# Early loads in one queue, and unread matrix products around the first turning

### What is the reference?

```python
e = jnp.stack([tbl_0[ids[:, 0]], ..., tbl_38[ids[:, 38]]], axis=1)     # 512 x 39 x 16
x1 = relu(einsum('bhd,bmd,shm->bsd', e,  e, W1) + b1)                  # s = 128
x2 = relu(einsum('bhd,bmd,shm->bsd', x1, e, W2) + b2)                  # s = 128
z  = concatenate([x1.sum(-1), x2.sum(-1), dense_ctx], axis=1)
y  = relu(relu(z @ W_top1 + b_top1) @ W_top2 + b_top2) @ W_top3
```

### What was edited?

All early loads go out on one queue, the ids first, and all W2 loads after the first part's rows have landed. The first three W2 subtractions move between the products of the first layer. TensorE runs 11 products of 512 columns, which nothing reads, ahead of the first turning, 8 within it (one after every second product), 4 behind it and 2 after the first row copies. A copy of one element is put at the head of ScalarE's work. Constants and the new semaphore are left out here.

```diff
-WARM = (0, 0, 0)
+WARM = (11, 4, 2)
+TURN_WARM = 2
+LOADS_EARLY = 0
+W2_LOW_AT = (3, 4, 5)
...
             sp.dma_start(ids_sb[:], ids.rearrange("p (k n) -> p k n", k=2)).then_inc(ids_in, 16)
+            sp.dma_start(select_raw[:], select).then_inc(select_in, 16)
+            sp.dma_start(fold_sb[:], fold).then_inc(fold_in, 16)
+            sp.dma_start(w1_fwd_sb[:], w1_fwd).then_inc(w1_in, 16)
+            sp.dma_start(w1_bwd_sb[:], w1_bwd).then_inc(w1_in, 16)
             for n in range(GROUPS):
-                if n == EARLY:
+                if n == LOADS_EARLY:
                     sp.wait_ge(gathered[0], 16 * FH[0])
...
-            for n in range(EARLY):
-                w2_low_piece(n)
             set_apart(0)
             x_low_part(0)
             for j in range(L1_TILES):
                 product(0, j)
+                if j in W2_LOW_AT:
+                    w2_low_piece(W2_LOW_AT.index(j))
                 if j == APART1_AT:
                     set_apart(1)
...
-            act.dma_start(select_raw[:], select).then_inc(select_in, 16)
-            act.dma_start(w1_fwd_sb[:], w1_fwd).then_inc(w1_in, 16)
-            act.dma_start(w1_bwd_sb[:], w1_bwd).then_inc(w1_in, 16)
-            act.dma_start(fold_sb[:], fold).then_inc(fold_in, 16)
...
-            for n in range(EARLY):
-                w2_high_piece(n)
+            act.wait_ge(zero_set, 1)
+            nc.scalar.copy(act_first[:], zero[:])
             x_high_part(0)
             first_factor(0)
-            for n in range(EARLY, GROUPS):
+            for n in range(GROUPS):
                 w2_high_piece(n)
...
                     last = nc.tensor.matmul(turned(c)[:, d * E[c]:(d + 1) * E[c]], emb_apart[:, c, :, d],
                                             fold_sb[:, FOLD[E[c]]], start=True, stop=True)
+                    if c == 0 and d % TURN_WARM == 0:
+                        keep_warm(1)
...
-                    nc.tensor.matmul(spare_bank[:, 0:P], w2_raw[:, 0:P], w2_raw[:, 0:P], start=True, stop=True)
-
-            pe.wait_ge(w2_in[0], 16)
+                    nc.tensor.matmul(spare_bank, select_sb[:, 0:P], select_sb[:, 0:BANK], start=True, stop=True)
+
+            pe.wait_ge(select_ready, 1)
             keep_warm(WARM[0])
```

### What does the profiler show before the change?

One profiled execution on the slowest core, in us unless ns is written; L12 is line 12 of the kernel. 1 busy time (PEld: TensorE's weight loads), 2 busy tenths in 40 slices (PEclk: granted clock), 3 DMA queues, 4 the chain that ended last, 5 costly groups with the idle time before them and its releaser, 6 DMA issues.

```text
span 122.9 us, 1625 instructions; the slowest of 8 cores (119.2 to 122.9 us)
## 1 busy us (share of the span) xinstructions
PE 96.3 (78%) x470; PEld 76.0 (62%) x470; DVE 79.7 (65%) x219; ACT 56.8 (46%) x188; POOL 70.7 (58%) x65
## 2 busy tenths in 40 slices
PE   0000076999809997999999999879999999996793
PEld 0000075888507875798656777558888888885691
DVE  2100914365175989989897366399998799896201
ACT  0422216622643156336972734937776887730000
POOL 0078108617732879965484775693888979980000
PEclk9999999999996899999999999999999999998555
DMA  1994199500000011290000000000000000000000
GB/s 37 268 244 140 20 256 247 88 3 11 5 3 5 1 8 5 23 317 20 0 0 0 0 0 3 0 0 0 8 0 0 3 0 0 0 0 0 0 0 0
DMA packets 4423, 5.26 MB, mean 43 GB/s; under 512 B 1564, under 2 KB 2652, under 8 KB 4415
## 3 DMA queue, kind: packets, MB, share of 16 engines
q1 hardware_dynamic: 3254, 3.73, 11.5%
q10 hardware_dynamic: 521, 1.28, 3.5%
q0 software_dynamic: 640, 0.17, 2.1%
HBM read 5.17 MB, written 0.00 MB: 42 GB/s over the span
## 4 chain that ended last, share of the span: by engine, by line
PE 66%; DVE 18%; DMA 8%; issue 5%; ACT 1%; ACTq 1%; DVEq 0%
PE banks L645 14%; PE banks L641 13%; PE banks L642 12%; PE banks L601 11%; DMA w_bwd_sb<-in_w_bwd 8%; DVE acc L420 5%; PE banks L576 5%; PE banks L591 3%; PE banks L727 3%; DVE w_low L361 2%; DVE emb_apart L370 2%; DVE prod L388 2%; PE banks L654 2%; PE banks L719 2%; DVE x_low L399 1%
## 5 line engine op out<-in xcount | busy, mean ns | idle before, releaser
L335 POOL TENSOR_TENSOR part<-part,scaled 128x512 f32<-128x512 f32 (+1 forms) x34 | 44.1, 1298 | 20.2 <-ACT scaled L537 17.3
L537 ACT ACTIVATE scaled<-banks,x 128x128 f32<-128x128 f32 x133 | 37.1, 375 | 23.5 <-PE banks L645 22.6
L420 DVE SCALAR_TENSOR_TENSOR acc<-banks,x,acc 128x128 f32<-128x128 f32 x131 | 36.1, 341 | 3.9 <-PE banks L645 3.9
L641 PE MATMUL banks<-w_high,x_high 128*128 128x512 f32 (+1 forms) x80 | 32.7, 408 | 0.5 <-ACT x_high L524 0.5
L645 PE MATMUL banks<-w_high,x_low 128*128 128x512 f32 (+1 forms) x80 | 31.7, 396 | 0.8 <-DVE x_low L399 0.8
L642 PE MATMUL banks<-w_low,x_high 128*128 128x512 f32 (+1 forms) x80 | 31.5, 393 | 0.0
L313 POOL DMA_INDIRECT emb<-in_tables,rows_sb x20 | 19.7, 987 | 13.4 <-PE banks L576 5.6
L601 PE MATMUL banks<-prod,w_sb 117*128 117x256 f32 (+1 forms) x42 | 17.9, 518 | 4.6 <-DVE prod L388 4.4
L576 PE MATMUL banks<-fold_sb,emb_apart 128*40 128x16 f32 (+1 forms) x96 | 7.4, 229 | 15.7 <-DVE emb_apart L370 15.6
L641 PEld LDWEIGHTS banks<-w_high,x_high 128*128 128x128 f32 x80 | 15.3, 192 | 5.3 <-issue 1.2
L645 PEld LDWEIGHTS banks<-w_high,x_low 128*128 128x128 f32 x80 | 15.2, 190 | 4.5 <-DVE x_low L399 1.2
(11 more groups left out here) (43 smaller groups left out, 65.1 us busy)
## 6 DMA issues: line engine op xcount, KB each, us to landing
w_raw<-in_w SPq DMA_DIRECT2D x9, 256.0 KB, 4.3
wt_z_sb<-in_wt_z SPq DMA_DIRECT2D x1, 512.0 KB
wt_sb<-in_wt SPq DMA_DIRECT2D x1, 512.0 KB
w_fwd_sb<-in_w_fwd ACTq DMA_DIRECT2D x1, 409.5 KB
w_bwd_sb<-in_w_bwd ACTq DMA_DIRECT2D x1, 409.5 KB
select_raw<-in_select ACTq DMA_DIRECT2D x1, 396.5 KB
emb<-in_tables,rows_sb POOLq DMA_INDIRECT x20
w_raw<-in_w SPq DMA_DIRECT2D x1, 192.0 KB
```

Source lines behind the costliest of these rows:

```text
L335: nc.gpsimd.tensor_tensor(part[:, t, 0:width], part[:, t, 0:width], scaled[:, (n - 1) % SCALED_RING, 0:width], ALU.add).then_inc(part_adde ...
L420: nc.vector.scalar_tensor_tensor(acc[:, odd, t, :], src, scalar, b2_rep[:] if opens and k == 0 else acc[:, odd, t, :], ALU.mult, ALU.add). ...
L537: last = nc.scalar.mul(dst[:, k * S:(k + 1) * S], l2_dst(bank)[:, k * S:(k + 1) * S], x0[:, t, m:m + 1])
L641: nc.tensor.matmul(dst, x1_high[:, tile], w2_high[:, cols], start=True, stop=False)
```

### How long did it take before?

| | before |
|---|---|
| time, median of three runs | 124.83 us |
| time of the profiled execution | 124.65 us |
| its span on the slowest core (core 5) | 122.9 us |
| spans of the eight cores | 119.2 to 122.9 us |
| busy: TensorE / VectorE / GpSimd / ScalarE | 96.3 / 79.7 / 70.7 / 56.8 us |
| chain that ended last, TensorE's share | 66% |
| chain, VectorE's and DMA's share | 18% and 8% |

### Faster or slower?

The edit cost 2.4% of the run time.

The change makes the kernel slower. The median of four runs is 129.42 us (127.53 to 129.74) beside 124.89 us for the kernel before (124.72 to 125.39), and the ratio is 1.0245 with a 95% interval of 1.0152 to 1.0338. The ratio leaves out the runs in which the cores of one die were slower than the others, and so stands for about 128 us (1.0245 times 124.89); the profiled execution took 127.53 us.

A forecast was written before the change was run, and what follows sets the result against it. It took the stretch up to turning, then the second gathers' 7.56 us, as the bound. 2.5 us earlier turning less 2.2 us for eight products plus 0.1 us gave about 0.4 us off: 124.4 us, range 122.8 to 125.9.

The forecast's parts named there:

- turning starts 2.5 us earlier: First part's turning: ids about 1.6 us earlier plus a W2 subtraction taken off VectorE, about 0.9 us, start it some 2.5 us earlier.
- 0.1 us is gained behind it: After turning: second gathers take 7.56 us regardless of clock; second turning started only some 0.2 us after its rows; gain 0.1 us.
- the price of a product inside the turning: Eight 512-column products inside the first turning, 0.23 us each at high clock, 0.43 us at low: 1.8 to 3.4 us.
- Mostly the high clock: Eight unread products inside the first turning run mostly at TensorE's high clock, so 2.2 us was taken for them.
- Earlier rows: First part's gathers: one queue with ids first brings them forward about 1.6 us; removing a VectorE subtraction saves about 0.9 us.
- A faster first layer brings little more: Behind the first turning: second gathers set the pace for 7.56 us; moved subtractions, 2.05 us of VectorE, fall in waiting time.
- The other side that I named: First turning: TensorE idles, eight products cost 3.4 us at low clock, gathers gain 1.6 us; 125.8 us; slower by over 0.2%: 0.33.
- the 0.9 us of the subtraction: Before the first mask: VectorE's last W2 subtraction delays taking up the landed rows; taking it off saves about 0.9 us.

### Why was the prediction wrong?

The prediction was 124.4 us, 0.4 us faster, from three steps: turning starts 2.5 us earlier, eight unread products inside it cost 2.2 us, and 0.1 us is gained behind it. Measured on the slowest cores they are 3.2 us earlier, 5.6 us more, and about 0.7 us lost.

**The main cause.** The eight 512-column products between the turning products make turning last 8.0 us instead of 2.4 us, and the second part's gathers wait for its end: they start at 20.59 us instead of 18.22 us, although turning starts 3.2 us earlier. With these eight alone taken out the kernel took 123.52 us, 1.5% under the kernel before, where the whole change took about 2.4% more. With the same eight moved behind the turning it took 124.66 us. With all 25 unread products and the old loads it took 132.45 us, in a single run.

**The step that failed: the price of a product inside the turning.** I took 0.23 us for each at TensorE's high clock and 0.43 us at its low one, 1.8 to 3.4 us for eight, and put breaking the turning at nothing. Those prices were read from 512-column products that stand in a row. Between small products the same product cost 0.51 us, and 0.82 us once the clock had fallen. Cut to 64 columns it still cost 0.44 us at the low clock: about half of the price is the break, not the columns. What the break consists of stays open; a change of weights alone it is not, as the 512-column products in a row load other weights each time too. The Trainium skill bears on this: "TensorE: Matmul & The Clock Gate", section "Single matmul latency", puts a single bf16 product of N columns at about (219 + N)/1.2 ns at the low clock. For 512 columns that is an estimate of 0.61 us, where one in a row took 0.43 us here. The trace agrees in kind; its 0.82 us is larger, and the measurement decides.

**"Mostly the high clock" failed too.** From the two prices I had taken 2.2 us for the eight. Windows of the changed kernel, slowest core (the stretch and its length in us, busy time and count of TensorE, its weight loads, VectorE, ScalarE and GpSimd, then the granted clock, the DMA share and GB/s):

```profile
7.69:12.35 4.66, 4.66 (x11) 3.43 (x11) 1.84 (x3) 0.00 (x0) 1.03 (x2) 1.00 0.34 78
12.35:15.50 3.15, 3.15 (x19) 2.02 (x18) 0.06 (x1) 0.00 (x0) 0.00 (x0) 0.97 0.96 260
15.50:20.25 4.75, 4.75 (x24) 2.80 (x23) 0.00 (x0) 0.00 (x0) 0.00 (x0) 0.50 0.96 259
22.30:25.40 3.10, 3.10 (x13) 2.58 (x11) 1.28 (x4) 2.83 (x6) 2.33 (x3) 0.50 0.10 13
```

By their durations the 11 products ahead ran at the low level (4.74 us for 11). The clock was high from about 12.35 to 15.5 us, where the products inside the turning show 0.49 to 0.56 us each, and then fell to 0.50, half of full speed or 1.2 GHz, in the middle of the turning, with TensorE busy all the while in this record; from there they show 0.80 us. On the other cores two to four of the eight ran at the high pace, and on cores 2 and 5 none. The products meant to stand in for work did not hold the clock, and each cost more for it.

**Earlier rows: right in kind, sized low.** I put the ids at 1.6 us earlier; they came 3.4 us earlier (the row numbers are added at 2.53 us instead of 5.92 us). Taking the subtraction out of the way of the first mask was to save 0.9 us; VectorE now takes the rows up 0.3 us after they landed instead of 0.9 us, so 0.6 us. But the rows took longer to land after the last gather, about 2.2 us (8.98 to 11.23 us) instead of 1.4 us (12.63 to 14.02 us). Masking began 3.4 us earlier, and turning 3.2 us, because the 11 products ahead ran on until 12.35 us. In "DMA: Bandwidth & Descriptors", section "Queues, rings and completion order", the Trainium skill says that each DMA engine takes turns between queues, a packet at a time. The ids' earlier arrival, once no second queue ran beside them, agrees; no run here separates the turns from the bytes.

**"A faster first layer brings little more" failed in this kernel.** The prediction said that behind the turning the second gathers set the pace, that the three subtractions moved between the products therefore cost nothing, and that 0.1 us is gained. In the changed kernel the gathers do not set it. Their last bytes moved by about 27.3 us, VectorE masked those rows at 28.41 us, and it had not idled for them; on the seven other cores it waited for 0.17 us at most. The chain from the end of turning to the second turning has no DMA in it. It runs through the four products behind the turning, which held the row copies until 2.0 us after it instead of 1.05 us, then through these pieces (start us, us, what), where line 697 is the two products after the first row copies and line 372 a moved subtraction:

```profile
23.18 0.85 PE banks L697 x2
...
27.49 0.60 DVE w_low L372
28.09 0.41 DVE prod L399
...
28.55 0.70 PE banks L610 x2
29.25 2.34 PE banks L583 x32
```

The second rows were masked 8.1 us after turning instead of 7.55 us, and 0.7 us was lost by the start of the second layer. No run separates the shares of the six products and the three subtractions in it.

The sum of the measured steps, 5.6 less 3.2 plus 0.7, is 3.1 us; the second layer started 3.05 us later (31.52 against 28.47 us).

**The other side that I named** was 1.0 us slower: the 11 products end early, TensorE idles, and the eight run at the low clock for 3.4 us while the gathers move only 1.6 us. Its sum is not clear, as 3.4 less 1.6 is 1.8; the 1.0 us needs the 0.9 us of the subtraction as well. In the changed kernel TensorE did not idle, and half of the eight ran low all the same. With the old loads it did idle, for 5.0 us, all eight ran low, and turning took 9.0 us, 6.6 us more and not 3.4: this way too had the price of a product wrong.

**What the moved loads were worth.** With the loads and subtractions moved (and ScalarE's one-element copy), and no unread product, the kernel took 123.54 us, 1.4% under the kernel before, although turning ended 3.7 us earlier. With turning short, the second gathers run into all ten W2 groups: their rows were masked about 10 us after turning instead of 7.55 us. When three W2 groups were loaded early again, with no product inside the turning, that fell to 8.0 us, the first rows came 1.8 us later instead, and the kernel took 124.14 us. In the changed kernel itself this did not show: the turning was so long that the DMA engines' share was down to 0.10 from 22.3 to 25.4 us, while the second gathers went out.

**The 17 products outside the turning brought nothing.** The kernel took 123.52 us with them and 123.54 us without any.

### What carries over to other kernels?

Price an unread product by the place it will stand in: in a row it costs its columns, between small products it costs the break as well, and on the path to a transfer that starts other work it costs all of it. If TensorE is to be kept busy, put the extra products where the next real work waits for something else, and no more of them than that wait is long: behind the turning here, eight more cost about 1.1 us instead of about 5 us inside it (the ratios 1.0245 and 0.985 of 125 us). No unread product saved time in any run of this case, so try the kernel without them first. When loads are moved out of one transfer's way, look at which later transfer they will now run beside.

### What did the runs show of the hardware?

- A 20 KB load issued at 0.74 us landed after 5.1 us with a second queue loading beside it and W2 behind it on its own queue, and, issued at 0.75 us, after 1.7 us with one queue, which had 397 KB behind it. No run separates the second queue from the bytes.
- In the kernel without the products inside the turning, the rows of a last gather issued at 20.22 us were waited for until 25.19 us, with the DMA engines over nine tenths busy until about 23 us. In the kernel before, the last of the same gathers was issued at 23.07 us and its rows were there by 25.51 us, with the engines' share at 0.63 from 22 to 24 us and 0.05 after.
- A 512-column product between small products cost 0.82 us at the low clock, and one of 64 columns 0.44 us; in a row 512 columns took 0.43 us.
- In the changed kernel the granted clock stands at 1.00 from 7.69 to 12.35 us although 512 columns took 0.43 us each there, the pace of 1.2 GHz. On core 5 it stands at 1.00 through the whole turning while each product shows 0.80 us. In these traces, until the record shows a first change, the pace has to be read from the durations.
